# Cutting the transposed softmax probabilities into three chunks per group of four heads instead of ten per tile

### Which function is being tuned?

```python
# x: (8, 512, 512), ctx: (8, 77, 512), 16 heads of width 32
x = layernorm(x + spectral_mix(x, w_qkv) @ w_out)
q, k, v = split_heads(x @ W_q + b_q), split_heads(ctx @ W_k + b_k), split_heads(ctx @ W_v + b_v)
scores = einsum('bhqd,bhkd->bhqk', q, k) / sqrt(32)
attn = softmax(where(mask == 0, -1e6, scores))
out = einsum('bhqk,bhkd->bhqd', attn, v)              # (8, 16, 512, 32)
x = layernorm(x + merge_heads(out) @ W_o + b_o)
x = layernorm(x + x @ int4(kernel) + bias + (x @ a) @ b)
```

### What does the change do?

The probabilities are cut by group: 308 rows as 103 + 103 + 102, the same three chunks in each of the four groups. A tile takes twelve transposes into three PSUM banks of four each; the copies out of PSUM are all 4 x 128 wide; the first bank's transposes wait for both halves of the scaled `probs`; the block of values is loaded by 6 pieces per part and not 12.

```diff
@@ -34,10 +34,7 @@
 GROUPS = D // P
 GH = XH // GROUPS
 GK = GH * KEYS
-HALF = 2 * GK
-CHUNK = 128
-TAIL = HALF - 4 * CHUNK
-BANKS = [(0, 4, CHUNK), (4, 4, CHUNK), (8, 2, TAIL)]
+KC = [(0, 103), (103, 103), (206, 102)]
 RANK = 16
 EPS = 1e-5
 MASKED = -1000000.0
@@ -61,26 +58,13 @@
         eng.wait_ge(sem, value)
 
 
-def chunk_at(h, k):
-
-    return 4 * h + k if k < 4 else 8 + h
-
-
-def group_chunks(g):
-
-    h, first = g // 2, 2 * (g % 2)
-    return [(m, chunk_at(h, first + m), TAIL if first + m == 4 else CHUNK) for m in range(3)]
-
-
 def v_pieces():
 
-    for odd in range(2):
-        for j in range(GH):
-            for m in range(3):
-                at = (2 * odd + m) * CHUNK - odd * GK
-                a, b = max(j * KEYS, at), min((j + 1) * KEYS, at + CHUNK, GK)
-                if a < b:
-                    yield odd, j, m, a - at, a - j * KEYS, b - a
+    for j in range(GH):
+        for c, (at, size) in enumerate(KC):
+            a, b = max(j * KEYS, at), min((j + 1) * KEYS, at + size)
+            if a < b:
+                yield j, c, a - at, a - j * KEYS, b - a
 
 
 def split_matmuls(nc, out, pieces):
@@ -984,10 +968,10 @@
         mask, mask_loaded = hand.mask, hand.mask_loaded
         hidden = sb("hidden", [P, NT, KEYS], I32)
         masked = sb("masked", [P, KEYS])
-        v_block = pair("v_block", [P, 3, GROUPS, P])
+        v_block = pair("v_block", [KC[0][1], len(KC), GROUPS, P])
         x1, res1, k_block, qT, oT, x2T = hand.x1, hand.x_first, hand.k_block, hand.qT, hand.xT[0], hand.x2T
         x2T_odd = [q[:, :, 0:P] for q in qT]
-        pT = pair("pT", [P, 10, S])
+        pT = pair("pT", [P, len(KC), GROUPS, S])
 
         x1T = oT
         w_o, w_ffn = ([sb(f"{w}_{k}", [P, NC, D], F32R) for k in ("hi", "lo")] for w in ("w_o", "w_ffn"))
@@ -1034,8 +1018,7 @@
 
         def turned_bank(s, t, c):
 
-            _, chunks, size = BANKS[c]
-            return shared_ps[s.bank(f"P{t}{c}")][0:size, 0:chunks * P].rearrange("p (k n) -> p k n", k=chunks)
+            return shared_ps[s.bank(f"P{t}{c}")][0:KC[c][1], :].rearrange("p (g n) -> p g n", g=GROUPS)
 
         @block.sync
         def _(sp):
@@ -1067,11 +1050,10 @@
 
                 wait_reuse(sp, oT_hi, i * NC)
                 for part in range(2):
-                    src = v_dram[part].rearrange("r (g b j d) -> r g b j d", b=2, j=GH, d=XHD)
-                    dst = v_block[part][:].rearrange("p m (g b) d -> p m g b d", b=2)
-                    for odd, j, m, row, key, n in v_pieces():
-                        sp.dma_start(dst[row:row + n, m, :, odd, j * XHD:(j + 1) * XHD].bitcast(F32),
-                                     src[bass.ds(i * KEYS + key, n)][:, :, odd, j, :]).then_inc(v_loaded, 16)
+                    src = v_dram[part].rearrange("r (g j d) -> r g j d", g=GROUPS, j=GH)
+                    for j, c, row, key, n in v_pieces():
+                        sp.dma_start(v_block[part][row:row + n, c, :, j * XHD:(j + 1) * XHD].bitcast(F32),
+                                     src[bass.ds(i * KEYS + key, n)][:, :, j, :]).then_inc(v_loaded, 16)
 
             def store(i, t):
                 sp.wait_ge(y_ready, nth(i, NT, t))
@@ -1155,15 +1137,14 @@
 
             def turn_probs(i, s, t, c):
 
-                if c < 2:
-                    pe.wait_ge(normed, nth(i, NT * 2, 2 * t + c))
+                if c == 0:
+                    pe.wait_ge(normed, nth(i, NT * 2, 2 * t + 1))
                 use = f"P{t}{c}"
                 wait_reuse(pe, freed, s.reusable(use))
-                _, chunks, size = BANKS[c]
-                for n in range(chunks):
-                    at = c * HALF + n * CHUNK if c < 2 else n * HALF + 4 * CHUNK
-                    last = nc.tensor.transpose(shared_ps[s.bank(use)][0:size, n * P:(n + 1) * P],
-                                               probs[:, t % 2, at:at + size], ident[:])
+                at, size = KC[c]
+                for g in range(GROUPS):
+                    last = nc.tensor.transpose(shared_ps[s.bank(use)][0:size, g * P:(g + 1) * P],
+                                               probs[:, t % 2, g * GK + at:g * GK + at + size], ident[:])
                 last.then_inc(turned, 1)
 
             def weigh_values(i, s, g):
@@ -1173,8 +1154,8 @@
                     pe.wait_ge(freed, s.emptied_before("P32"))
                     pe.wait_ge(turned_hi, nth(i, NT * 3, NT * 3 - 1))
                 wait_reuse(pe, freed, s.reusable(use))
-                pieces = [([v[0:size, m, g, :] for v in v_block], [p[0:size, k, :] for p in pT])
-                          for m, k, size in group_chunks(g)]
+                pieces = [([v[0:size, c, g, :] for v in v_block], [p[0:size, c, g, :] for p in pT])
+                          for c, (_, size) in enumerate(KC)]
                 split_matmuls(nc, shared_ps[s.bank(use)][:], pieces).then_inc(filled, 1)
 
             def project_o(i, s, t):
@@ -1374,8 +1355,8 @@
 
             def split_probs(i, s, t, c):
                 act.wait_ge(turned, nth(i, NT * 3, 3 * t + c))
-                first, chunks, size = BANKS[c]
-                nc.scalar.activation(pT[0][0:size, first:first + chunks, t * P:(t + 1) * P], turned_bank(s, t, c),
+                size = KC[c][1]
+                nc.scalar.activation(pT[0][0:size, c, :, t * P:(t + 1) * P], turned_bank(s, t, c),
                                      ACT.Copy).then_inc(turned_hi, 1)
 
             def split_o(i, s, g):
@@ -1655,10 +1636,11 @@
                           shared_ps[s.bank(f"T{t}")][:].rearrange("p (c n) -> p c n", c=NC))
 
             def split_probs(i, s, t, c):
-                first, chunks, size = BANKS[c]
+                size = KC[c][1]
                 dve.wait_ge(turned_hi, nth(i, NT * 3, 3 * t + c))
-                hi, lo = (x[0:size, first:first + chunks, t * P:(t + 1) * P] for x in pT)
-                nc.vector.tensor_tensor(lo, turned_bank(s, t, c), hi.bitcast(F32), ALU.subtract).then_inc(freed, 1)
+                tok = slice(t * P, (t + 1) * P)
+                nc.vector.tensor_tensor(pT[1][0:size, c, :, tok], turned_bank(s, t, c),
+                                        pT[0][0:size, c, :, tok].bitcast(F32), ALU.subtract).then_inc(freed, 1)
 
             def find_hidden(i):
                 dve.wait_ge(mask_loaded, nth(i, 1, 0) * 16)
```

### Where does the old version spend its time?

The page is one execution under the profiler, slowest core; times in us unless marked ns, Lnnn a source line. Parts: engine busy times, 40 slices in busy tenths (PEclk is TensorE's granted clock), DMA queues, the critical chain, the costliest instruction groups (busy, mean ns, idle before and its releaser), DMA issues. The chain is left out here.

```text
span 961.4 us, 14768 instructions
## 1 busy us (share of the span) xinstructions
PE 908.4 (94%) x4412; PEld 746.1 (78%) x4412; DVE 661.0 (69%) x1128; ACT 368.5 (38%) x1403; POOL 336.1 (35%) x310
## 2 busy tenths in 40 slices
PE   4898999999999999999869999999999999999887
PEld 4784888888888888888758888888878888788675
DVE  2363456666656565655767887979889798887957
ACT  3152220101010101011278566656457555666610
POOL 2000243232323232233325635444544354434633
PEclk8997999999999999999969999999999999999999
DMA  5944200212112120204243122231313114030021
GB/s 179 325 150 164 99 1 35 98 47 85 61 71 88 43 87 1 88 4 135 85 124 98 29 86 68 49 111 24 92 56 95 64 25 136 10 93 18 20 77 44
DMA packets 73099, 76.03 MB, mean 79 GB/s; under 512 B 39319, under 2 KB 41623, under 8 KB 73055
## 3 DMA queue, kind: packets, MB, share of 16 engines
q1 hardware_dynamic: 73055, 75.49, 24.3%
HBM read 52.60 MB, written 22.87 MB: 79 GB/s over the span
## 5 line engine op out<-in xcount | busy, mean ns | idle before, releaser
L1371 ACT ACTIVATE probs<-score_ps,top_s 128x77 f32<-128x77 f32 x512 | 158.9, 359 | 37.4 <-DVE top_s L1681 37.4
L1371 ACT ACTIVATION_READ_ACCUMULATOR probs<-score_ps,top_s 128x1 f32 x512 | 123.8, 242 | 0.0
L1520 POOL TENSOR_TENSOR probs<-probs,per_total 128x616 f32<-128x616 f32 x64 | 82.2, 1301 | 64.4 <-DVE per_total L1688 64.3
L1513 POOL TENSOR_TENSOR rstd<-ve,half_power 128x1 f32<-128x1 f32 x64 | 41.7, 652 | 154.0 <-DVE ve L1711 153.9
L738 POOL TENSOR_TENSOR vals<-qs_prod 128x512 f32<-128x512 f32 x32 | 41.0, 1293 | 128.9 <-DVE qs_prod L820 128.9
L729 POOL TENSOR_TENSOR mix_rstd<-mix_ve,half_power 128x1 f32<-128x1 f32 x32 | 22.0, 687 | 175.5 <-DVE mix_ve L839 175.5
L1676 DVE COPY_PREDICATED score_ps<-hidden,masked 128x616 f32<-128x616 int32 x64 | 65.7, 1026 | 10.8 <-PE score_ps L90 10.7
L688 ACT ACTIVATE v_sb<-v_ps 128x512 f32<-128x512 f32 x32 | 18.9, 593 | 135.6 <-PE v_ps L90 135.6
L695 ACT ACTIVATE qT_hi<-vals 128x512 fp32r<-128x512 f32 x32 | 19.4, 631 | 122.2 <-POOL vals L738 106.1
L1378 ACT ACTIVATE pT_hi<-shared_ps 128x512 fp32r<-128x512 f32 (+1 forms) x96 | 47.8, 542 | 43.0 <-PE shared_ps L1165 42.4
L90 PE MATMUL shared_ps<-w_ffn_hi,xT_hi 128*128 128x512 f32 x120 | 49.5, 412 | 8.6 <-DVE xT_lo L1634 6.2
(11 more groups left out here) (218 smaller groups left out, 2651.7 us busy)
## 6 DMA issues: line engine op xcount, KB each, us to landing
x_tok<-in_x SPq DMA_DIRECT2D x8, 1024.0 KB, 5.8
x_res<-in_x SPq DMA_DIRECT2D x8, 1024.0 KB, 7.7
x_between<-mix_x SPq DMA_DIRECT2D x32, 256.0 KB, 2.0
x<-x_between SPq DMA_DIRECT2D x8, 1024.0 KB, 5.6
x_tok<-x_between SPq DMA_DIRECT2D x8, 1024.0 KB, 5.7
out<-y_out SPq DMA_DIRECT2D x32, 256.0 KB, 2.0
wqkv_sb<-in_w_qkv SPq DMA_DIRECT2D x4, 768.0 KB, 7.7
keys_split<-w_q_hi SPq DMA_DIRECT2D x8, 154.0 KB, 5.6
```

What stands on the lines that cost most here:

```text
L1371: nc.scalar.activation(probs[:, t % 2, j * KEYS:(j + 1) * KEYS], score_ps[:, g, k * KEYS:(k + 1) * KEYS], ACT.Exp, bias=top[:, t % 2, j:j ...
L1513: nc.gpsimd.tensor_tensor(rstd[:, n:n + 1], ve[:, n:n + 1], half_power[:], ALU.pow).then_inc(rstd_ready, 1)
L1520: nc.gpsimd.tensor_tensor(p, p, per_total[:, t % 2, h * heads:(h + 1) * heads].unsqueeze(2) .to_broadcast([P, heads, KEYS]), ALU.mult).the ...
```

### What were the times without the change?

| | before |
|---|---|
| time, median of 3 | 963.15 us |
| profiled execution, time / span | 963.15 us / 961.4 us |
| TensorE busy | 908.4 us (94%) |
| VectorE busy | 661.0 us (69%) |
| ScalarE busy | 368.5 us (38%) |
| GpSimd busy | 336.1 us (35%) |

### What was expected?

The prediction took TensorE to bound the stage, busy 58.85 of 60 us in a steady stretch. It summed 963.15 + 7.0 for transposes + 1 for new waits to about 971 us, range 966 to 976, with chance 0.72 of within 1%.

### Faster or slower?

Run time went up by 0.63%.

| | before | after |
|---|---|---|
| time, median of 6 runs | 960.93 us (958.61 to 964.45) | 966.75 us (966.02 to 968.16) |
| ratio, 95% interval | | 1.0063 (1.0043 to 1.0083) |
| span of the profiled execution | 961.4 us | 964.6 us |
| TensorE busy | 908.4 us | 917.6 us |
| VectorE / ScalarE / GpSimd busy | 661.0 / 368.5 / 336.1 us | 666.7 / 376.8 / 337.8 us |

The account below looks back on a forecast made before the run.

Parts of the forecast that it names:

- The cut to 103 should return nothing: Transposes of probabilities on TensorE: 0.109 us each whether 128 or 104 wide, so narrower ones save nothing.
- 7.0 us, nearly all of it on the path: TensorE's transposes go from 10 to 12 per tile: 64 more at 0.109 us, nearly all lengthening the kernel.
- The wider copies hide: Third bank's copies, 256 to 512 columns: VectorE pays 8.6 us more, ScalarE 7.4 us, most of it hidden.
- The rival, VectorE's 8.6 us showing by half: VectorE meets TensorE where banks are handed over: 4.3 us more, about 974.5 us; slower by over 1%, chance 0.26.
- The later wait for scaled probabilities costs little: First bank's wait for the second half: little cost, as the chain reaches those transposes from TensorE, not GpSimd.
- About 1 us of new waits in all: Wider third-bank copies free a bank up to 0.5 us later, put at about 1 us of waits in total.
- banks of the ring that come free later: Banks that the wider third-bank copies release up to 0.5 us later, the source of the 1 us term.

### Why was the prediction right, and what in it was not?

The forecast was 971 us, within 1% of before, from a sum of 963.15 + 7.0 (transposes) + 1 (new waits). Measured were 966.75 us against 960.93, +5.8 us and 0.63% where +8 was forecast. The time lies inside the range of 966 to 976 us, though only just. The sum started from 963.15 us, and the median of six runs of that kernel is 960.93, so 2.2 of the 4.3 us between 971 and 966.75 come from its start. Two terms of it were mis-sized as well. The transposes, at 7.0 us, were too large, with 3.7 us when they alone were added; the waits, at 1 us, were too small, as about 2 us more came with the whole change. That these errors partly cancel was luck.

**The main cause is the two more transposes per tile on TensorE, the engine that sets the pace.** With these alone put into the kernel before, it took 965.68 us against 962.0, +3.7 of the 5.8 us (ratio 1.0039, 1.0020 to 1.0059).

- *"The cut to 103 should return nothing"*: right. Twelve transposes took 1.31 us after the change, 0.109 us each, as at 128 and 104 before. The Trainium skill, "TensorE: Matmul & The Clock Gate", section "LDWEIGHTS (loading the stationary operand)", puts a weight load at its columns over 1.2 ns; by that, as an estimate, a load of 103 columns takes 86 ns and one of 128 takes 107 ns, and if loads set the pace twelve would take 1.03 us, as the ten before, so that the change would cost nothing. The trace shows that loads did not set the pace here: it stayed at 0.109 us.
- *"7.0 us, nearly all of it on the path"*: this step failed in size. Of 8 x 0.109 = 0.87 us per step, 0.47 us showed with the transposes alone. The two of the step's first tile of queries fall ahead of a product that waits for VectorE anyway, and that wait went from 0.74 to 0.49 us; those of its fourth and last tile fall ahead of the value products, where another 0.2 us were idle. The test: the same eight transposes per step, four each in the first and the last tile and none in the two between, left the steady step at 58.17 us against 58.16. I had read a TensorE busy 98% of the stretch as one without slack, when its short waits stood right behind half of the added work.
- *The wider copies hide*: right. With the copies alone widened the kernel took 961.12 us against 962.0 (0.9996, 0.9977 to 1.0016). The rival, VectorE's 8.6 us showing by half, fell.
- *The later wait for scaled probabilities costs little*: right. With that wait split again the changed kernel took 966.61 us and kept all its step lengths.
- *"About 1 us of new waits in all"*: not the size, nor the kind. That term stood for banks of the ring that come free later. What came instead is one chain in the second step (a step takes one sequence), which grew by 4.2 us, 3.5 us of it by this chain: a predicated copy of VectorE that takes 0.8 us undisturbed took 3.75 us beside GpSimd's adds and scalings, TensorE waited 2.33 us for VectorE, and then its granted clock fell to 0.58 over 544 to 548 us, so most of these 4 us ran at the lower of its two levels, 1.2 and not 2.4 GHz; twelve products took 4.42 and not 2.87 us. With GpSimd's four bias adds of that step cut to one column, the copy took 1.44 us, the wait 0.57 us, the clock held, the step took 58.43 and not 61.93 us, and the kernel came to 964.08 us against 961.2. Against this the last step with scores became 1.9 us shorter, with TensorE idle 2.9 us in it and not 5.7. Together the two make 4.2 - 1.9 = 2.3 us, of which the transposes alone made 0.5, and the five steps between them add 3.1 us; so the total looks like the simple sum, and is not.

On the collision the trace shows that the predicated copy, whose mask and data both lie in SBUF, stretches, while the maximum over PSUM that follows each copy takes 0.80 us all 64 times. The Trainium skill, "SBUF — State Buffer", section "Who interferes with whom", says that a VectorE instruction with two SBUF inputs contends with a GpSimd instruction that reads SBUF, that the one issued first has the shared ports for its whole instruction and that the other blocks. The trace agrees that the copy is held up beside GpSimd's work, 3.75 us against 0.80. On the order it shows otherwise, if the start in the trace is taken for the issue: after the change the copy was pending from 529.47 us, and two scalings that GpSimd began at 530.17 us and behind it both ran ahead of it, to 532.56 us; it ended at 533.22.

What stays open is what decides who gets in at the seam between two GpSimd instructions. With transposes and wide copies together in the old cut the collision did not come (second step 58.44 us), though the copy began 0.7 us ahead of GpSimd's first scaling there too. What is left is the new cut itself, with its six instead of twelve loads per part of the values and its layout; it was not tried apart.

For the shorter last step with scores the traces go further. In it two of VectorE's predicated copies took 1.84 and 1.77 us before, and 1.83 and 1.77 us with the transposes alone (steps of 50.34 and 50.40 us). With the wide copies alone they took 0.87 and 1.78 us (49.64 us), after the change 0.87 and 0.78 us (48.43 us). With transposes and wide copies together in the old cut they took 0.87 and 0.81 us, and the step 50.23 us, of which 1.55 us is a fall of the clock behind a wait of 1.70 us; without it, by estimate, 48.7 us. So most of this gain comes with transposes and wide copies, without the new layout. No run changed these copies by themselves, so that they are its cause is not shown.

### What carries over to other kernels?

Work added to the pacing engine is charged by where it stands: look for the next wait of that engine behind it, and count only what exceeds that wait. An engine at 98% can still take 0.87 us per step for nothing if it goes ahead of the right waits, so a cut that needs more transposes should put the extra ones there. Where VectorE reads two SBUF operands beside back-to-back GpSimd work, check each such instruction's longest time and not only its mean; here one such collision cost 3.5 us, as much as the added transposes alone (3.7 us). Before two single profiles are compared, look for stretches of lower granted clock in each.

### What did the runs show of the hardware that was not expected?

- Transposes of float32 run at 0.109 us each back to back, at 128, 104, 103 and 102 columns of stationary operand alike.
- A VectorE copy that started while GpSimd was at its adds was passed over by two GpSimd instructions that started after it (3.75 us instead of 0.80), and in another kernel, with the same lead of 0.7 us, it got in at the first seam (1.42 us). The outcome came back to 0.01 us in a second kernel with the same cut.
- A single wait of 2.33 us of TensorE, in the middle of a stretch at full clock, was followed by a granted clock of 0.58 in the stretch from 544 to 548 us, which cost another 1.55 us on twelve products; a wait of 2.32 us in a second kernel was followed by the same. Waits of 0.5 to 0.8 us in every step left the clock at 1.00. Between these the outcome went both ways: waits of 1.70 us in the last step with scores left it at 1.00 in four kernels, and in a fifth twelve products took 4.42 us behind one; behind waits of 1.77 to 1.86 us in the closing it fell in five profiles of eight.
